# Attention outputs copied one exponential earlier, and output projections moved to the fifth and eighth step of a half step

### What is the reference?

```python
x = L0_attn_x                          # (16, 1024, 256) f32
xn = layernorm(x)
q = (xn @ Wq).reshape(B, T, 16, 16)    # 16 heads of 16
k = repeat((xn @ Wk).reshape(B, T, 4, 16), 4, axis=2)
v = repeat((xn @ Wv).reshape(B, T, 4, 16), 4, axis=2)
weights = softmax(einsum('bqhd,bkhd->bhqk', q, k) * 16 ** -0.5)
s = einsum('bhqk,bkhd->bqhd', weights, v).reshape(B, T, 256) @ Wo
g = silu(ffn(xn))                      # gated FFN, 256 -> 768 -> 256, dequantised weights
out = x + s * g
```

### Which lines change?

The copy of the outputs of the half step before stands in ACT's program behind the third exponential of step kt 1 instead of the fourth. The projections of the batch before, which were in every third step from step 5 on (kt 5, 0, 3, 6, 1, 4, 7, 2 of the first four half steps), are in kt 4 and kt 7 of each of the first four half steps. The waits are the same ones, and nothing is computed more or less.

```diff
     TURN_KT = 2
-    PROJECT = {5 + 3 * n: (n // QT, n % QT) for n in range(KT)}
+    PROJECT = {KT * (n // 2) + (4, 7)[n % 2]: (n // QT, n % QT) for n in range(KT)}
...
                         nc.scalar.activation(probs[:, kt % NR, j], psum[:, use % S_BANKS],
                                              ACT.Exp, scale=SCORE_SCALE).then_inc(s_read, 1)
-                        if kt == LAG - 1 and j == 3:
+                        if kt == LAG - 1 and j == 2:
                             if hs:
                                 copy_outputs(b, hs - 1)
                             elif b:
                                 copy_outputs(b - 1, HALF_STEPS - 1)
```

### What did one profiled run look like?

One profiled execution on the slowest core, in us unless ns is written; L12 is line 12 of the kernel. 1 busy time (PEld: TensorE's weight loads), 2 busy tenths in 40 slices (PEclk: granted clock), 3 DMA queues, 4 the chain that ended last, 5 costly groups with the idle time before them and its releaser, 6 DMA issues.

```text
span 3307.1 us, 74850 instructions
## 1 busy us (share of the span) xinstructions
PE 3187.4 (96%) x29379; PEld 1101.2 (33%) x29379; DVE 2777.6 (84%) x2999; ACT 2591.3 (78%) x5025; POOL 697.7 (21%) x903
## 2 busy tenths in 40 slices
PE   7999999997999999999999999999999999999997
PEld 3555555551222222222222222222222222222222
DVE  5555555559999999999999999999999999999992
ACT  2443444335989898989899999999998989898986
POOL 3544454440020202020101111110102020202012
PEclk9999999997999999999999999999999999999999
DMA  3223222331232222323242322222233222232311
GB/s 95 86 82 89 76 82 86 88 93 30 72 73 82 67 85 60 95 54 96 53 106 58 99 78 68 78 70 79 70 87 67 86 62 85 60 95 53 103 56 65
DMA packets 323493, 253.64 MB, mean 77 GB/s; under 512 B 126848, under 2 KB 283776, under 8 KB 323200
## 3 DMA queue, kind: packets, MB, share of 16 engines
q1 hardware_dynamic: 323200, 249.56, 27.7%
HBM read 155.06 MB, written 93.32 MB: 75 GB/s over the span
## 4 chain that ended last, share of the span: by engine, by line
PE 59%; ACT 15%; issue 2%; DMA 0%; POOL 0%; ACTq 0%; DVE 0%; POOLq 0%; SPq 0%
PE psum L911 29%; PE psum L898 16%; ACT probs L1005 13%; PE psum L123 10%; PE psum L930 4%; ACT o_sum L980 2%; PE psum L921 1%; DMA inv_wide<-inverses 0%; ACTq L1004 0%; DMA inverses<-inv_b 0%; POOL y_b L1070 0%; DMA wo<-w_o 0%; DVE minus_max L152 0%; POOL o_norm_t L1063 0%; POOL y_b L1072 0%
## 5 line engine op out<-in xcount | busy, mean ns | idle before, releaser
L152 DVE TENSOR_REDUCE minus_max<-psum 128x1 f32<-128x1024 f32 x2048 | 2351.6, 1216 | 143.7 <-PE psum L123 116.1
L1005 ACT ACTIVATE probs<-psum 128x512 f32<-128x512 f32 x4096 | 2194.0, 597 | 193.4 <-PE psum L898 121.9
L911 PE MATMUL psum<-probs,v_ones 128*32 128x256 f32 x16384 | 1309.2, 391 | 50.3 <-ACT o_sum L980 50.3
L898 PE MATMUL psum<-q_stack,k_stack 50*128 50x512 f16 x4096 | 1249.7, 383 | 4.9 <-DMA wo<-w_o 4.8
L123 PE MATMUL psum<-k_stack,q_stack 48*128 48x512 f16 x4096 | 1224.4, 385 | 15.7 <-DVE minus_max L152 14.5
L911 PEld LDWEIGHTS psum<-probs,v_ones 128*32 128x32 f32 x16384 | 326.5, 108 | 849.1 <-issue 428.2
L898 PEld LDWEIGHTS psum<-q_stack,k_stack 50*128 50x128 f16 x4096 | 251.8, 93 | 866.9 <-ACT probs L1005 739.4
L1054 POOL CAST max_parts<-max_turned 16x128 f16<-16x128 f32 x127 | 35.5, 280 | 1645.1 <-ACT max_turned L989 1645.1
L442 DVE SCALAR_TENSOR_TENSOR h_t<-psum,silu_gate 128x512 f32<-128x512 f32 x192 | 132.8, 692 | 224.0 <-ACT silu_gate L673 224.0
L564 PE MATMUL psum<-xn_high,w_half 128*128 128x512 f16 x768 | 292.3, 381 | 8.8 <-issue 8.8
L564 PE MATMUL psum<-xn_low,w_half 128*128 128x512 f16 x768 | 292.1, 380 | 0.0
(11 more groups left out here) (76 smaller groups left out, 1469.7 us busy)
## 6 DMA issues: line engine op xcount, KB each, us to landing
q_stack<-q_parts SPq DMA_DIRECT2D x768, 64.0 KB, 2.6
outputs<-o_sum SPq DMA_DIRECT2D x128, 256.0 KB, 2.0
x_t<-x SPq DMA_DIRECT2D x32, 512.0 KB, 4.4
q_parts<-parts SPq DMA_DIRECT2D x64, 256.0 KB, 2.1
gate_rows<-gate_t SPq DMA_DIRECT2D x32, 512.0 KB, 3.2
x_b<-x SPq DMA_DIRECT2D x16, 1024.0 KB, 7.7
gate_b<-gate_rows SPq DMA_DIRECT2D x16, 1024.0 KB, 10.4
o_b<-outputs SPq DMA_DIRECT2D x64, 256.0 KB
```

The source lines that it names most:

```text
L152: self.nc.vector.tensor_reduce(self.minus_max[:, half, unit:unit + 1], self.psum[:, bank:bank + 2].rearrange("p a n -> p (a n)"), AX.X, AL ...
L898: pe.matmul(psum[:, use % S_BANKS], maxima.k_stack[rows, g, kt * P:(kt + 1) * P], maxima.q_stack[rows, g, half, HEAD_AT[j]], start=True, s ...
L911: ins = pe.matmul(psum[32 * j:32 * j + 32, O_BANK, queries], maxima.v_ones[:, g, kt], probs[:, kt % NR, HEAD_AT[j], queries], start=(kt == ...
L1005: nc.scalar.activation(probs[:, kt % NR, j], psum[:, use % S_BANKS], ACT.Exp, scale=SCORE_SCALE).then_inc(s_read, 1)
```

### How fast was the old version?

| | before |
|---|---|
| median of 3 runs (lowest to highest) | 3309.15 us (3308.21 to 3312.71) |
| profiled execution | 3308.9 us, span 3307.1 us |
| PE busy | 3187.4 us, 96% of the span |
| DVE busy | 2777.6 us, 84% |
| ACT busy | 2591.3 us, 78% |
| POOL busy | 697.7 us, 21% |
| chain that ended last, by engine | PE 59%, ACT 15%, issue 2% |
| idle of L911 (weighted values) behind ACT o_sum L980 | 50.3 us |

### Faster or slower?

Run time stayed within half a per cent, up by 0.3%.

| | before | after |
|---|---|---|
| median of 11 runs | 3309.66 us | 3319.16 us |
| ratio, 95% interval | | 1.003 [1.0021, 1.0039] |
| span of the profiled execution | 3307.1 us | 3317.3 us |

The kernel became 9.5 us slower, 0.3%. The granted clock is 0.99 in both, and both have 74850 instructions, so the difference should lie in waiting.

The account below looks back on a forecast made before the run. The prediction took PE and ACT to run in lockstep and wait for each other around the copy. A loss of 32 to 38 us and 6 us gained summed to plus 26 to 32 us: 3337 us, range 3300 to 3352.

Parts of the forecast that it names:

- The gain at the copy: At the copy behind the third exponential: PE gains at most 0.15 us of its 0.42 us wait.
- The place of the loss: After the copy: ACT idles some 0.35 us for the product, then PE stalls on score banks at the turn and in kt 3.
- The size of the loss: Net 0.25 to 0.3 us lost in each of about 127 half steps, 32 to 38 us.
- just served in time: Score banks in kt 2: PE was only just served, so banks coming free about 0.4 us later make it stall.
- counter-case: ACT catches up within the banks' slack, PE keeps 0.15 us over 127 half steps: about 3284 us; chance of faster 0.18.
- The lag: Exponentials of kt 2 begin about 0.4 us later (0.55 less 0.15), with PE stalls at the turn and in kt 3.
- the owed exponential: The fourth exponential, which ACT still has to do after the early copy: 0.55 us.
- The projections: Projections keep their cost, but none falls on the turning step: 0.40 us in each of 15 batches, 6 us gained.
- 0.35 us of idle: ACT, free at about 2010.9, idles some 0.35 us for PE's last product ahead of the early copy.

### Why the prediction had the direction and missed the size

**The main cause.** The early copy is what made the kernel slower: with the projections moved alone it took 3306.3 us, with the copy moved as well 3319.16, a loss of 12.9 us or 0.10 us in each of 127 half steps (a half step is 8 steps, kt 0 to kt 7). It loses on PE. The score tiles, the turned maxima and the projections go through three PSUM banks in turn. With the copy behind the third exponential of kt 1, the fourth one and the first two of kt 2 come later, and PE waits for a bank at the fourth score tile of kt 2 and then at the turn: it gains 0.16 us behind the copy, loses 0.10 and 0.18 at these two places, and is 0.09 us behind when the first product of kt 3 starts. With the turn one step later, in kt 3, the same early copy is a gain of 5.2 us (3302.28 against 3307.5 us) instead of a loss of 12.9.

**The gain at the copy: right.** The prediction said that PE would get back at most 0.15 us of its 0.42 us wait, since the copy also needs the last product. Measured: 0.16 us, the product behind the copy starting 1.43 instead of 1.59 us after the last one of the old half step.

**The place of the loss: right for the turn, wrong for kt 3.** That ACT would idle for the product (0.22 us in the profile) and PE then stall on banks at the turn was forecast. The 0.10 us at the fourth score tile, just ahead of the turn, was not. The stall was forecast to go on in kt 3; but there the second score tile starts 0.23 us behind the first after the change (2000.04 less 1999.81), and 0.25 before (1995.85 less 1995.60): no new stall.

**The size of the loss: the step that failed.** The prediction let the exponentials of kt 2 come 0.4 us late and took PE to be "just served in time" by the three banks, so that it put 0.25 to 0.3 us lost on each half step, 32 to 38 us. Measured: 0.10 us and 12.9 us; with the 3.3 us that the moved projections give back, that is the 9.5 us. The mechanism was right; the term was mis-sized because the forecast put the slack of the banks at nothing; only its counter-case named it. In the kernel before, the second exponential of kt 2, which frees the turn's bank, ended 0.26 us before PE started the turn. After the change it ended 0.33 us later, counted from the last product, but the turn started only 0.12 us later (2.82 against 2.70 us).

The lag also ended sooner than forecast. The second exponential of kt 2 starts 0.34 us late (2.15 against 1.81 us), the third only 0.04 us (2.63 against 2.59). Before the change these two started 0.78 us apart, because ACT itself stood there for PE's third score tile, which comes behind the product that waits for the copy; after the change ACT fills that time and they start 0.48 us apart. ACT's read of the turned maxima then starts at 3.58 us (1999.79 less 1996.21), against 3.56 before (1995.68 less 1992.12).

A smaller part of the miss is the price of the owed exponential. The prediction took 0.55 us, which it had itself called the pace at which PE delivers scores. The five exponentials behind the copy start 0.48 us apart after the change (1.92 us from the first start to the fifth).

The Trainium skill, in "ScalarE: Activation LUTs", section "What ACT_TABLE_LOAD costs", gives 186 ns and 0.833 ns an element for an ACTIVATE with immediate scale and bias, and about 93 ns of overlap between two in a row. For 512 elements an estimate from that is 613 ns long and 520 ns apart; the traces here have a median length of 597 ns and starts 480 to 490 ns apart, so both are a little shorter and the overlap is a little larger.

**The projections: right in direction, half the size.** The prediction took the 0.40 us of longer wait on ACT in kt 2 as the gain in each of 15 batches, 6 us. With the projections moved alone the median fell by 3.3 us, and by the trace 0.19 us a batch. Before, the half step with its one projection in kt 2 took 19.82 us, 1.36 more than one without a projection (18.46), where two projections elsewhere cost 2.12 (20.58), 1.06 each. So the one in kt 2 was dearer by 0.30 us, not 0.40. And the prediction let the others keep their cost, but the two half steps that share the projection in kt 1 took 42.10 us with five projections, so that one cost only about 0.94 us. Moving it gave back 0.12 us, which leaves 0.18.

**What wasn't seen: the two parts lean on each other.** With the early copy alone the kernel took 3332.08 us, so moving the projections is worth 12.9 us with the early copy (to 3319.16), against 3.3 us with the late one. A projection in kt 1 is issued by PE ahead of the last product, and the early copy, standing ahead of an exponential that was ready, waited 1.28 us for it.

**The counter-case** was that ACT would catch up within the banks' slack and PE keep its 0.15 us, for 3284 us. ACT did catch up, but only with the third exponential of kt 2, and the banks of the fourth score tile and of the turn are freed by the first and the second. With the turn moved to kt 3, a small part of that gain stays, 0.04 us a half step or 5 us.

### What carries over to other kernels?

Before pricing a delay, read from the trace how long before its use each buffer came free: only what goes beyond that slack is lost. And look for a place where the delayed engine used to wait, since there the lag ends: here 0.34 us of lag became 0.04 from one exponential to the next. Read an engine's own pace from a stretch in which it is behind and has its data, not from one in which it runs in step with its producer. When two engines wait for each other around a copy, look at the next instructions that need a bank, and move what can be moved (here the turn) out of their way. And price two parts of a change together where one decides what stands ahead of the product that the other waits for.

### What did the runs show that was not expected?

Moving the turn of the maxima by one step changes the sign of the copy's move: 12.9 us lost with the turn in kt 2, 5.2 us gained with it in kt 3, with the same 0.22 us of idle on ACT ahead of each copy in both. ACT's exponentials of 597 ns start 480 to 490 ns apart when their scores are there, so they overlap by about 0.11 us. A copy that doesn't wait overlaps too: before, it started at 2011.44, while the exponential ahead of it ended at 2011.56. So a copy that waits loses this 0.12 us as well as the 0.22 us of idle that the profile shows, 0.34 us in all; the prediction's 0.35 us of idle is close to this sum.
